# Graph attention on one core: masked scores as one product with digit rows, one-hots of edge lanes from products of six-row codes

**Profiler page.** How to read it: one execution, slowest core, us unless ns; L and a number is a source line. 1 busy time by engine, 2 the same in 40 slices (tenths; PEclk the granted TensorE clock), 3 DMA queues, 4 the chain that set the end, 5 groups by cost and what they waited for, 6 DMA issues and landing times. The chain is left out here.

```text
span 4213.2 us, 58087 instructions
## 1 busy us (share of the span) xinstructions
PE 2740.6 (65%) x19499; PEld 1811.3 (43%) x19499; DVE 2594.8 (62%) x8005; ACT 564.2 (13%) x1352; POOL 2215.1 (53%) x2253
## 2 busy tenths in 40 slices
PE   0320002888995898868887999999995655555551
PEld 0100001666764666735554555555553322222221
DVE  9001003888845888878886666666662666666667
ACT  0000000000010000000001222222220222222220
POOL 3777774666506666266663444444443445444440
PEclk9555555777866777778887999999995666676665
DMA  5110002111121111111111000000000000000010
GB/s 88 52 37 13 7 7 62 21 21 22 17 81 22 22 22 22 8 28 25 25 23 11 9 9 10 10 9 10 10 8 16 17 18 18 17 17 18 17 15 4
DMA packets 125028, 91.63 MB, mean 22 GB/s; under 512 B 59542, under 2 KB 110678, under 8 KB 124118
## 3 DMA queue, kind: packets, MB, share of 16 engines
q0 software_dynamic: 70912, 41.10, 7.2%
q1 hardware_dynamic: 53846, 46.89, 4.7%
HBM read 60.42 MB, written 27.41 MB: 21 GB/s over the span
## 5 line engine op out<-in xcount | busy, mean ns | idle before, releaser
L732 POOL DMA_INDIRECT rel_rows<-message_table,message_indices x640 | 644.0, 1006 | 437.2 <-issue 173.8
L1287 POOL DMA_INDIRECT flow_x<-node_table,flow_index x440 | 422.6, 960 | 498.8 <-DVE flow_index L1302 390.1
L1653 POOL DMA_INDIRECT att_kv_rows<-kv_table,att_index x440 | 419.2, 953 | 445.6 <-DVE att_index L1664 322.2
L795 DVE TENSOR_SCALAR rel_source_onehot<-rel_sources,node_numbers 128x384 bf16<-128x384 f16 x2000 | 535.4, 307 | 191.7 <-remote 148.6
L1425 PE MATMUL flow_acc_bwd<-flow_onehot_j,flow_by_q 128*128 128x512 bf16 x2640 | 573.7, 337 | 0.0
L393 POOL DMA_INDIRECT sorted_edges<-stage,sorted_row x416 | 429.1, 1032 | 191.9 <-issue 126.5
L870 PE MATMUL p_rel_picked<-rel_source_onehot,rel_h_parts 128*96 128x384 bf16 x2000 | 446.7, 393 | 18.9 <-issue 9.8
L1689 DVE TENSOR_REDUCE att_tile_max<-p_att_scores 128x4 f32<-128x512 f32 x440 | 292.0, 687 | 252.4 <-PE p_att_scores L1803 176.3
L870 PEld LDWEIGHTS p_rel_picked<-rel_source_onehot,rel_h_parts 128*96 128x96 bf16 x2000 | 302.9, 153 | 156.6 <-issue 17.5
L1036 POOL DMA_INDIRECT sum_rows<-node_table,src_indices x280 | 270.4, 966 | 149.9 <-issue 74.5
L1801 PE MATMUL p_att_scores<-att_mask,identb 128*128 128x512 bf16 x440 | 237.4, 540 | 135.1 <-ACT att_parts_turned L1737 135.1
(11 more groups left out here) (286 smaller groups left out, 4762.1 us busy)
## 6 DMA issues: line engine op xcount, KB each, us to landing
message_table<-message_rows SPq DMA_DIRECT2D x50, 320.0 KB, 2.1
rel_rows<-message_table,message_indices POOLq DMA_INDIRECT x640
rel_sources<-source_rows SPq DMA_DIRECT2D x80, 96.0 KB
flow_x<-node_table,flow_index POOLq DMA_INDIRECT x440
att_kv_rows<-kv_table,att_index POOLq DMA_INDIRECT x440
sorted_edges<-stage,sorted_row POOLq DMA_INDIRECT x416
sum_sources<-source_rows SPq DMA_DIRECT2D x40, 128.0 KB
sum_rows<-node_table,src_indices POOLq DMA_INDIRECT x280
```

The source lines that it names most:

```text
L732: pool.indirect_dma_start(out=rows[b][:, t, :], out_offset=None, in_=d["messages"], in_offset=bass.IndirectOffsetOnAxis(ap=s["idx_msg"][:, ...
L795: last = dve.tensor_scalar(which[g % 2][:, c, :], srcs[b][:], s["node"][:, c:c + 1], None, ALU.is_equal)
L1287: pool.indirect_dma_start(out=X[b][:, t, 0:F], out_offset=None, in_=d["nodes"], in_offset=bass.IndirectOffsetOnAxis(ap=ibuf[b][:, t:t + 1] ...
L1653: pool.indirect_dma_start(out=KV[b][:, t, :], out_offset=None, in_=d["kv"], in_offset=bass.IndirectOffsetOnAxis(ap=ibuf[b][:, t:t + 1], ax ...
```

**Starting point.**

| | before |
|---|---|
| time, median of 3 | 4211.62 us (4210.79 to 4212.05) |
| profiled execution, its time / its span | 4215.03 us / 4213.2 us |
| PE busy, of the span | 2740.6 us (65%) |
| VectorE (DVE) busy | 2594.8 us (62%) |
| GpSimd (POOL) busy | 2215.1 us (53%) |
| ScalarE (ACT) busy | 564.2 us (13%) |

**Task.**

```python
q = (x @ Wq).reshape(N, 4, 8); k = (x @ Wk).reshape(N, 4, 8); v = (x @ Wv).reshape(N, 4, 8)
scores = jnp.einsum('ehd,ehd->eh', q[dst], k[src]) / sqrt(8)
m = jax.ops.segment_max(scores, dst, num_segments=N)
e = jnp.exp(scores - m[dst])
denom = jax.ops.segment_sum(e, dst, num_segments=N)
msg = jax.ops.segment_sum(e[:, :, None] * v[src], dst, num_segments=N)
out = (msg / jnp.maximum(denom, 1e-16)[:, :, None]).reshape(N, 32) @ Wo
x = x + out
```

**Change tried.** One-hots no longer come from VectorE's comparison. A lane is written as high * 16 + low, and six-row codes are set up so that the product of an edge's code and a lane's code is 1 less the squared distances of the two pieces; Relu of it is the one-hot. TensorE turns the codes of a group (one transpose), makes the one-hots of both orientations by products into two PSUM banks of their own (four banks' worth per group), and ScalarE takes each with a Relu to SBUF. For the mask, a lane is also written as three digits (8, 4 and 4 values); each edge has 16 digit entries of 0 or -1, and they stand as rows beside the three score parts, 64 + 48 rows for four tiles, so that one product per tile, against a constant with 1e30 in the digit rows, gives the masked score. The turned rows are copied by ScalarE for two halves of four tiles, eight copies in place of four. PSUM banks for masked scores go from four to three. On VectorE the scores move ahead of the messages; on TensorE the turning of the parts moves ahead of the sums. Constants are built by VectorE during the sorting of the edges, the edges' codes and digits by VectorE and GpSimd ahead of the attention loop. The constants' base rows, the buffer declarations and the sort's two input buffers, now in space shared with other tiles, are left out here.

```diff
+CODE = 6
+HALF = G // 2
+DIGITS = (8, 4, 4)
+LOW = DIGITS[1] * DIGITS[2]
+NDIGITS = sum(DIGITS)
+SROWS = HALF * NDIGITS + 3 * HALF * HEADS
+assert DIGITS[0] * DIGITS[1] * DIGITS[2] == P and SROWS <= P
...
+def attention_constants(s, sb, sem, st):
...
+        dve.tensor_scalar(row[:, 0:2, :], n2[0:K], 2.0, None, ALU.mult)
+        dve.memset(row[:, 2:4, :], -1.0)
+        v.done(dve.tensor_tensor(n2[0:K], n2[0:K], n2[0:K], ALU.mult))
+        dve.tensor_scalar(row[:, 4, :], n2[0:K, 0, :], -1.0, None, ALU.mult)
+        dve.tensor_scalar(row[:, 5, :], n2[0:K, 1, :], -1.0, 1.0, ALU.mult, ALU.add)
+        eye = ident[0:K, 0:K]
+        dve.tensor_reduce(of_row[:], eye.rearrange("p (t j) -> p j t", j=CODE), AX_X, ALU.add)
+        v.done(dve.tensor_reduce(of_tile[:], eye.rearrange("p (t j) -> p t j", j=CODE), AX_X, ALU.add))
+        v.done(dve.tensor_scalar(code[:], row[:, 0, :], of_row[:, 0:1], None, ALU.mult))
+        for j in range(1, CODE):
+            v.done(dve.scalar_tensor_tensor(out=code[:], in0=row[:, j, :], scalar=of_row[:, j:j + 1], in1=code[:],
+                                            op0=ALU.mult, op1=ALU.add))
+        for t in range(G):
+            dve.tensor_scalar(s["lane_code"][:, t, :], code[:], of_tile[:, t:t + 1], None, ALU.mult)
...
+        dve.tensor_scalar(base[0:S, 0, :], base[0:S, 0, :], -NEG, is_part[0:S, 0:1], ALU.mult, ALU.add)
+        v.done(dve.tensor_tensor(tile[0:S, 0, :], tile[0:S, 0, :], tile[0:S, 1, :], ALU.add))
+        for t in range(HALF):
+            dve.tensor_scalar(s["score_pick"][:, t, :], base[0:S, 0, :], tile[0:S, 0, t:t + 1], None, ALU.mult)
+
+    return dve_part
...
+                    constants(dve)
...
+                    pool.wait_ge(lanes_split, 4)
+                    for i, x in enumerate((digit[0], low)):
+                        pool.tensor_copy(code[:, :, i], x[:])
+                        pool.tensor_tensor(code[:, :, 2 + i], x[:], x[:], ALU.mult)
+                    pool.memset(code[:, :, 4:CODE], 1.0)
+                    first = 0
+                    for i, n in enumerate(DIGITS):
+                        for x in range(n):
+                            pool.tensor_scalar(digits[:, :, first + x], digit[i][:], float(x), 1.0, ALU.is_equal, ALU.subtract)
+                        first += n
...
+                    v = Steps(dve, ls)
+                    v.done(dve.tensor_copy(lane[:], s["dstl"][:]))
+                    dve.tensor_scalar(piece[0][:], lane[:], 4, None, ALU.arith_shift_right)
+                    dve.tensor_scalar(piece[1][:], lane[:], 2, DIGITS[1] - 1, ALU.arith_shift_right, ALU.bitwise_and)
+                    dve.tensor_scalar(piece[2][:], lane[:], DIGITS[2] - 1, None, ALU.bitwise_and)
+                    v.done(dve.tensor_scalar(piece[3][:], lane[:], LOW - 1, None, ALU.bitwise_and))
+                    for x, y in zip(digit + [low], piece):
+                        dve.tensor_copy(x[:], y[:]).then_inc(lanes_split, 1)
...
-            PR = 4
+            PR = 3
...
-            pOT = ps(st2, "p_att_onehot", [P, 2 * BANK], BF16)
+            pOT = [ps(st2, f"p_att_onehot{i}", [P, BANK]) for i in range(2)]
...
-                    def onehots(i, g, b):
-                        dve.wait_ge(o_done, g + 1)
-                        for t in range(G):
-                            last = dve.tensor_scalar(hot[b][:, t, :], s["iotab"][:],
-                                                     s["dstl"][:, bass.ds(g * G + t, 1)], None, ALU.is_equal)
-                        last.then_inc(hot_ready, 1)
+                    at = lambda b, k: sc[b][:, :, HALF * NDIGITS + k * HALF * HEADS:HALF * NDIGITS + (k + 1) * HALF * HEADS]
 
                     def scores(i, g, b):
                         v = Steps(dve, vs, g * VS)
@@ -1676,9 +1760,10 @@
                         dve.wait_ge(q_done, g + 1)
                         v.done(dve.tensor_tensor(prod[:], pQ[:, 0:G * F].rearrange("p (t f) -> p t f", f=F),
                                                  KV[b][:, :, 0:F], ALU.mult))
-                        v.done(dve.tensor_reduce(sc[b][:, 0].rearrange("p t h -> p (t h)"),
-                                                 prod[:].rearrange("p t (h e) -> p (t h) e", e=DH), AX_X, ALU.add))
-                        split_parts(dve, v, sc[b][:]).then_inc(parts_ready, 1)
+                        v.done(dve.tensor_reduce(at(b, 0),
+                                                 prod[:].rearrange("p (a t) (h e) -> p a (t h) e", a=2, e=DH), AX_X, ALU.add))
...
                         stage(indices, i, k, 0)
                         stage(maxima, i, k, 2, range(0, G // 2))
                         stage(gaps, i, k, 3)
-                        stage(onehots, i, k, 0)
+                        stage(scores, i, k, 1)
                         stage(messages, i, k, 3)
-                        stage(scores, i, k, 1)
                         stage(maxima, i, k, 2, range(G // 2, G))
                         stage(maxima_parts, i, k, 2)
...
-                    def masks(i, g, b):
-                        act.wait_ge(ot_done, g + 1)
-                        flat = lambda x: x[:].rearrange("p t e -> p (t e)")
-                        act.copy(flat(OT[b]), pOT[:]).then_inc(ot_copied, 1)
-
-                        act.activation(flat(away[b]), pOT[:], ACT.Identity, scale=-NEG, bias=negb[:, 0:1])\
-                            .then_inc(ot_copied, 1)
+                    def codes(i, g, b):
+                        act.wait_ge(code_turned, g + 1)
+                        act.copy(codeT[b][:], pP[0:CODE * G, 0:P]).then_inc(code_copied, 1)
+                        act.copy(sc[b][:, :, 0:HALF * NDIGITS],
+                                 digits[:, bass.ds(g * G, G), :].rearrange("p (a t) v -> p a (t v)", a=2))                            .then_inc(code_copied, 1)
+
+                    def onehots(i, g, b):
+                        act.wait_ge(o_done, g + 1)
+                        for n in range(4):
+                            out = (OT if n < 2 else hot)[b][:, n % 2 * HALF:(n % 2 + 1) * HALF, :]
+                            act.wait_ge(hot_done, g * 4 + n + 1)
+                            act.activation(out.rearrange("p t e -> p (t e)"), pOT[n % 2][:], ACT.Relu)\
+                                .then_inc(hot_copied, 1)
 
                     def parts(i, g, b):
                         act.wait_ge(parts_turned, g + 1)
-                        for h in range(HEADS):
-                            last = act.activation(partT[b][:, h, :], pP[0:3 * G * HEADS, 0:P], ACT.Copy,
-                                                  scale=only[:, h:h + 1])
-                        last.then_inc(parts_copied, 1)
+                        for x in range(2):
+                            for h in range(HEADS):
+                                last = act.activation(partT[b][:, x, h, :], pP[0:SROWS, (1 + x) * P:(2 + x) * P], ACT.Copy,
+                                                      scale=only[:, h:h + 1])
+                            last.then_inc(parts_copied, 1)
...
+                        stage(codes, i, k, 0)
                         stage(exponentials, i, k, 3)
-                        stage(masks, i, k, 0)
+                        stage(onehots, i, k, 0)
                         stage(parts, i, k, 1)
+                        stage(keep_maxima, i, k, 2)
                         stage(keep_sums, i, k, 3)
-                        stage(keep_maxima, i, k, 2)
...
-                    def turn_onehots(i, g, b):
-                        pe.wait_ge(hot_ready, g + 1)
-                        for t in range(G):
-                            last = pe.transpose(pOT[:, t * P:(t + 1) * P], hot[b][:, t, :], s["identb"][:])
-                        last.then_inc(ot_done, 1)
+                    def turn_codes(i, g, b):
+                        pe.wait_ge(parts_copied, g * 2 + 2)
+                        pe.transpose(pP[0:CODE * G, 0:P], code[:, bass.ds(g * G, G), :].rearrange("p t j -> p (t j)"),
+                                     s["identb"][:]).then_inc(code_turned, 1)
+
+                    def onehots(i, g, b, n):
+                        if n == 0:
+                            pe.wait_ge(code_copied, g * 2 + 1)
+                        pe.wait_ge(hot_copied, g * 4 + n + 1)
+                        x = n % 2 * HALF
+                        if n < 2:
+                            for t in range(HALF):
+                                last = pe.matmul(pOT[n % 2][:, t * P:(t + 1) * P], lane_code[:, x + t, :], codeT[b][:],
+                                                 start=True, stop=True)
+                        else:
+                            last = pe.matmul(pOT[n % 2][:], codeT[b][:],
+                                             lane_code[:, x:x + HALF, :].rearrange("p t e -> p (t e)"), start=True, stop=True)
+                        last.then_inc(hot_done, 1)
...
                     def turn_parts(i, g, b):
                         pe.wait_ge(parts_ready, g + 1)
```

(128 more changed lines are left out.)

2 lines of the change are left out of this document (added).

**Predicted.** The step was taken as bound by hand-overs: 2.4 us of wait and about 1.4 us of masks go, 1 us returns, some 2.7 us times 55 groups is 150 us, less under 10 us set-up: 4070 us, range 3970 to 4190.

**Outcome.** New time over old: 1.0228, so slower.

The changed kernel takes 4310.26 us against 4212.25 us beside it: 1.0228 times as long (95% interval 1.0217 to 1.0239), 98 us slower. The prediction was 4070 us, with a range of 3970 to 4190 us.

What follows compares the result with a forecast made beforehand.

Steps and rivals of the forecast that it cites:

- the 150 us that the prediction expected: Attention loop: some 2.7 us of each 16.0 us step saved, times 55 groups.
- the coupling by three banks: Attention loop: three score banks couple VectorE and TensorE more tightly; no size was given.
- 2.4 us a step of TensorE waiting for one-hots: Attention loop: TensorE's wait for VectorE's one-hots, 2.4 us a group, goes when the comparison leaves VectorE.
- The set-up was put under 10 us: Ahead of the attention loop: the added set-up costs under 10 us.
- Eight mask products: TensorE in the loop: eight products of 0.54 us go, 4.3 us a group, about 1.4 us of masks on the path.
- a floor of 9.9 us: Attention loop: the gathers alone need about 9.9 us a group, below the forecast steps of 13.3 us.
- The rival that was named: Attention loop: engines starve while gathers run; twice the ScalarE instructions stretch steps by 1 us, giving 4265 us; slower 0.13.
- the estimated 6: ScalarE in the loop: without the mask pass but with Relus and copies, an estimated 6 us, still under the step.

**Why the prediction was wrong.**

**The main cause of the measured 98 us.** About two thirds, 65 us, lie in the loop, and come from TensorE's new order together with one PSUM bank less for masked scores: the eighth score of a group waits for VectorE's maximum, and the last one-hot product and the score parts that start the next step stand behind it. With only these moved ahead of the last two scores the changed kernel fell from 4369.0 to 4283.3 us on one chip, by 85.7 us, of its excess of 102 us there. The rest is set-up: from GpSimd's last work ahead of the layer to the loop's first gather it takes 100.9 us, not 65.7. The set-up stays in the reordered kernel, which is only 16.4 us slower than the kernel before; by estimate (16.4 less the 35.2 of set-up) its loop is some 19 us shorter than the old one, against the 150 us that the prediction expected of the change.

How the 85.7 us divide is open in part. Three banks alone, in the old order, cost the kernel before 0.72% (0.55 to 0.89), about 30 us; four banks in the new order were not tried, nor the same reordering in the kernel before, which might gain by it too. And the digit rows alone, with VectorE's one-hots, the old order and four banks, left the loop an estimated 28 us longer, so order and bank are not all that costs.

**The steps that failed.** *Named and not priced: the coupling by three banks.* The prediction said that three score banks couple VectorE and TensorE more tightly, and put nothing into its sum for it. Scores waiting for VectorE's maxima went from 0.3 to 47.4 us between 3500 and 4000 us, and what stood behind them in TensorE's order cost the 85.7 us above, 1.6 us a step.

**Taken as gained: 2.4 us a step of TensorE waiting for one-hots.** The wait moved. Waiting for VectorE's one-hots was 77.8 us between 3500 and 4000 us; waiting for ScalarE's Relus, at the same place in the step, is 127.9 us there. Moving the Relus ahead of ScalarE's exponentials changed nothing (4370.5 against 4369.0 us): they still started 1.9 us after the last gather's issue, 7.0 us after TensorE's products.

**The set-up was put under 10 us.** It came to 35.2 us: GpSimd takes 47.6 us for sixteen digit rows, and the loop waits for it. With the rows on VectorE they took 15.3 us and the set-up fell by 20 us. The Trainium skill, "GPSIMD Engine Reference", section "8. Key points", calls VectorE about twice as fast for elementwise work; here it was 3.1 times (47.60 over 15.28).

**Eight mask products were taken as 1.4 us on the path.** No row showed that they stood there. They are gone, and TensorE's busy time a step is 9.1 us against 8.9: other products came in, and the clock is granted 0.50 throughout against 0.70, with a score product at 0.60 us where the old ones took 0.54 and 0.55 in the mean. Even with one gather of eight, which takes the gathers out of the way, the step was 10.38 us, not below the 10.23 us of the kernel before: VectorE was relieved, and TensorE, busy 87%, took its place. The Trainium skill, "TensorE: Matmul & The Clock Gate", section "Part 1: The HAM clock gate", says the throttled 1.2 GHz is the default and activity releases 2.4 GHz; the traces agree in that, in the loop, only the kernels with the mask products (0.61 to 0.85) or with filler products (0.54) show more than 0.50. They also show 0.50 beside 87% recorded busy time, which that sentence alone does not explain. That the lower clock costs the gain was not shown: filler products raised it only to 0.54, with no change in the step.

**The gathers were read as a floor of 9.9 us beside the step.** They are part of it: without seven of eight the step fell from 15.77 to 10.23 us in the kernel before and from 17.05 to 10.38 us in the changed one (on another chip). The rival that was named, engines held up while gathers run and a step longer by 1 us, was the right side: the step is longer by 1.3 us.

**What was right:** VectorE's work fell by 1.6 us a step, and ScalarE came to 5.3 us, near the estimated 6 and not itself the limit.

**What to carry to other kernels.**

Taking 1.6 us a step off VectorE gained nothing here, because hand-overs bound the step: ask for each wait that is removed what the next releaser of the same instruction will be. Before giving up a PSUM bank, follow in program order what stands behind the instruction that will wait for it, and put work for the next step ahead of it. Price set-up instructions on the engine that runs them, at its own rate and its place ahead of the loop.

**What the runs showed of the hardware.**

- GpSimd issued the gathers at 0.94 us each, 1.25 us apart. In 23 of the 28 steps of the changed kernel between 3500 and 4000 us, from some 3 us after a step's first gather on, work released by TensorE started 1.3 to 7.2 us after TensorE's record of its end. The first three maxima of a step had no such delay, and work released by VectorE started within 0.1 us. In two steps, of 11.1 us each, the Relu started 1 us after its products, although gathers ran. With one gather of eight it started 0.1 us after them.
- In three more of these steps, of 22 us each, TensorE's own products were late: until the gathers ended they came mostly 1.4 to 2.1 us apart, and the profile shows nothing that they waited for. TensorE's ends are modelled, and whether in the other steps its products or its signals are late stays open; it wasn't tried.

```profile
3698.88 0.19 PE L1891 MATMUL p_att_rows<-att_q_parts,att_onehot_turned 128*128 x1 [1.24 <-issue]
3700.28 0.19 PE L1891 MATMUL p_att_rows<-att_q_parts,att_onehot_turned 128*128 x1 [1.21 <-issue]
3701.70 0.19 PE L1891 MATMUL p_att_rows<-att_q_parts,att_onehot_turned 128*128 x1 [1.23 <-issue]
```

- TensorE stayed at 0.50 granted clock at 87% recorded busy time (the changed kernel with one gather of eight) and had 0.85 at 71% (the kernel before with one gather of eight).
